# Two-layer graph attention: merged AND, in-place XOR, and for a quarter of the blocks the far sum as a difference of products

**Trace summary.** How to read it: one execution, slowest core, us unless ns; L and a number is a source line. 1 busy time by engine, 2 the same in 40 slices (tenths; PEclk the granted TensorE clock), 3 DMA queues, 4 the chain that set the end, 5 groups by cost and what they waited for, 6 DMA issues and landing times.

```text
span 775.8 us, 23504 instructions
## 1 busy us (share of the span) xinstructions
PE 629.9 (81%) x9936; PEld 538.6 (69%) x9936; DVE 624.7 (81%) x1092; ACT 589.7 (76%) x518; POOL 69.4 (9%) x103
## 2 busy tenths in 40 slices
PE   0827999999999945879996898978889978989860
PEld 0813666666666625878986898978889968988860
DVE  4855465656464456789999999999989999999998
ACT  0778454545454347999998999998999998999841
POOL 0580000000000000000000000000000000030055
PEclk9956999999999967999999999999999999999885
DMA  6723979898988021001010010010010010010022
GB/s 226 302 101 112 391 286 363 319 365 314 368 315 335 16 70 56 2 3 57 3 55 5 3 57 3 3 57 3 3 56 3 3 57 3 3 57 3 2 69 95
DMA packets 20968, 88.08 MB, mean 114 GB/s; under 512 B 2305, under 2 KB 11393, under 8 KB 11393
## 3 DMA queue, kind: packets, MB, share of 16 engines
q1 hardware_dynamic: 19712, 86.06, 29.0%
q10 hardware_dynamic: 1152, 0.49, 0.3%
HBM read 82.28 MB, written 4.26 MB: 112 GB/s over the span
## 4 chain that ended last, share of the span: by engine, by line
PE 40%; DVE 32%; issue 14%; ACT 12%; DMA 2%; POOL 1%; SPq 0%; DVEq 0%; ACTq 0%; POOLq 0%
PE ps L1249 21%; PE ps L1311 11%; DVE arena_a L988 10%; ACT arena_a L656 9%; DVE arena_a L980 4%; PE ps L1214 4%; DVE arena_b L1000 3%; DVE arena_a L971 3%; PE ps L1194 2%; ACT arena_b L604 2%; DMA arena_b<-in_x_dram 2%; DVE arena_b L364 1%; DVE hx L795 1%; POOL bd L493 1%; DVE hT L1114 1%
## 5 line engine op out<-in xcount | busy, mean ns | idle before, releaser
L1311 PE MATMUL ps<-arena_b,arena_a 128*128 128x99 bf16 x8192 | 392.0, 210 | 71.2 <-DVE arena_a L980 37.4
L1311 PEld LDWEIGHTS ps<-arena_b,arena_a 128*128 128x128 fp8e4 x8192 | 381.1, 99 | 82.1 <-issue 80.1
L656 ACT ACTIVATE arena_a<-arena_a,nsj 128x2048 int8<-128x2048 f32 x216 | 413.9, 1993 | 17.2 <-PE ps L1311 14.5
L1249 PE MATMUL ps<-arena_b,adjT 128*128 128x388 bf16 x1024 | 180.5, 333 | 13.3 <-ACT arena_b L604 13.3
L980 DVE TENSOR_TENSOR arena_a<-arena_a,adjT 128x1024 uint32<-128x1024 uint32 x128 | 153.6, 1219 | 18.8 <-ACT arena_a L656 18.7
L1249 PEld LDWEIGHTS ps<-arena_b,adjT 128*128 128x128 fp8e4 x1024 | 99.6, 98 | 84.8 <-ACT arena_b L604 10.5
L988 DVE TENSOR_TENSOR arena_a<-arena_a,adjT 128x1024 uint32<-128x1024 uint32 x128 | 154.6, 1215 | 2.8 <-PE ps L1311 2.8
L557 ACT ACTIVATE adjT<-ps 128x1024 uint16<-128x1024 uint16 x64 | 62.2, 1021 | 95.8 <-PE ps L1214 95.8
L752 DVE TENSOR_SCALAR arena_a<-arena_a 128x2048 fp8e4<-128x2048 int32 x48 | 58.5, 1223 | 11.8 <-DMA arena_a<-in_adj_dram 11.6
L872 DVE RECIPROCAL rstd<-std 128x2 f32<-128x2 f32 x16 | 2.6, 165 | 70.5 <-ACT std L610 70.5
L493 POOL TENSOR_TENSOR bd<-bd,hx 128x128 f32<-128x128 f32 x64 | 31.4, 490 | 239.6 <-ACT hx L627 207.7
(11 more groups left out here) (138 smaller groups left out, 355.6 us busy)
## 6 DMA issues: line engine op xcount, KB each, us to landing
arena_a<-in_adj_dram SPq DMA_DIRECT2D x64, 1024.0 KB, 7.0
arena_a<-si_rows SPq DMA_DIRECT2D x8, 1024.0 KB, 4.7
arena_b<-in_x_dram SPq DMA_DIRECT2D x4, 512.0 KB, 8.4
arena_c<-in_x_dram SPq DMA_DIRECT2D x16, 128.0 KB, 5.2
x_rows<-arena_c SPq DMA_DIRECT2D x16, 128.0 KB, 1.9
arena_a<-x_rows SPq DMA_DIRECT2D x2, 1024.0 KB, 4.9
out_dram<-arena_a SPq DMA_DIRECT2D x8, 256.0 KB, 2.1
arena_b<-in_L_gnn_w_att_dram ACTq DMA_DIRECT2D x1, 128.0 KB, 6.4
```

The lines of the kernel that those rows point to most:

```text
L656: last = nc.scalar.activation(near_i8[u % RING][:, :, p], srow[g], ACT.Sign, scale=-1.0, bias=nsj[:, h, jj * 4 + 2 * k + p:jj * 4 + 2 * k ...
L1249: last = nc.tensor.matmul(ps_l0[s % 2][B % 2], adj_f8[:, J // 2, B * P:(B + 1) * P, J % 2], v0[:, J, :], start=(J == 0), stop=(J == NB - 1))
L1311: ins = nc.tensor.matmul(ps_acc[:, bank, at:at + W1], (far_f8[k] if b else near_f8[(2 * jj + k) % RING])[:, n * P:(n + 1) * P, p], v1[:, 2 ...
```

**Old kernel.**

| what | value |
|---|---|
| median of three runs | 780.98 us |
| the profiled execution's own time | 777.93 us |
| its span | 775.8 us |
| PE busy | 629.9 us (81%) |
| DVE busy | 624.7 us (81%) |
| ACT busy | 589.7 us (76%) |

**Task.**

```python
si = jnp.einsum('nhd,d->nh', h, a1)
sj = jnp.einsum('nhd,d->nh', h, a2)
e = si[:, :, None] + sj.T[None, :, :]
e = jnp.where(e > 0, e, ALPHA * e)            # leaky ReLU
e = jnp.where(adj[:, None, :] > 0, e, NEG_INF)
attn = jax.nn.softmax(e, axis=-1)
out = jnp.einsum('nhm,mhd->nhd', attn, h)
```

**Change tried.** AND is one instruction for a pair of units; XOR overwrites the near buffer, once PE has used it, and comes after the AND of the next pair; the ring holds four pairs. PE multiplies near(jj) and then far(jj - 1). In pairs 1, 2, 4 and 6 the second unit has no XOR: its near blocks are multiplied by 198 columns (the near features, and the far features negated, added to the far sum), and the adjacency codes themselves by the far features. A small DVE instruction makes the negated features once per head and such pair. DVE takes a comparison in seven pairs, not five. Several small tensors share memory, and gamma and beta are loaded later.

```diff
-        DVE_PAIRS = (1, 3, 5, 6, 7)
+        DVE_PAIRS = (1, 2, 3, 4, 5, 6, 7)
+        TAKEN_PAIRS = (1, 2, 4, 6)
...
             nc.vector.tensor_tensor(dst[:, :, 2, :], prod, dst[:, :, 1, :], ALU.subtract).then_inc(v1_made, 1)
+            if c in TAKEN_PAIRS:
+                dve.wait_ge(v1_made, h * NCH + c + 1)
+                at = group_at[c]
+                nc.vector.tensor_scalar(v1[:, at + 2 * CH:at + 2 * CH + 2], v1[:, at + 5:at + 9:2],
+                                        -1.0, None, ALU.mult).then_inc(v1_taken, 1)
...
-                if u >= RING:
-                    act.wait_ge(q_used, u - RING + 3)
-                    act.wait_ge(rest_made, u - RING + 3)
+                if pair >= RING:
+                    act.wait_ge(far_used, pair - RING + 1)
...
-                nc.vector.tensor_tensor(near_u32[u % RING], near_u32[u % RING], adjacency(g, jj, k),
-                                        ALU.bitwise_and).then_inc(q_made, 1)
...
-                nc.vector.tensor_tensor(far_u32[k], near_u32[u % RING], adjacency(g, jj, k), ALU.bitwise_xor)\
-                    .then_inc(rest_made, 1)
+                both = pair_u32[pair % RING][:, ks]
+                nc.vector.tensor_tensor(both, both, adjacency(g, jj, ks), ALU.bitwise_and)\
+                    .then_inc(near_made, ks.stop - ks.start)
+
+            def keep_far(h, g, jj):
+
+                pair = (2 * h + g) * PAIRS + jj
+                dve.wait_ge(near_used, pair + 1)
+                ks = slice(0, 1) if jj in TAKEN_PAIRS else slice(0, 2)
+                both = pair_u32[pair % RING][:, ks]
+                nc.vector.tensor_tensor(both, both, adjacency(g, jj, ks), ALU.bitwise_xor).then_inc(far_made, 1)
...
+                if jj > 0:
+                    keep_far(h, g, jj - 1)
+                else:
+                    keep_far(*before, PAIRS - 1)
                     sums(*before)
...
+                if taken and far:
+                    stationary = adj_f8[:, 2 * jj + 1, g * HALF + n * P:g * HALF + (n + 1) * P, p]
+                else:
+                    stationary = pair_f8[(g * PAIRS + jj) % RING][:, k, rows, p]
+                if taken and not far:
+                    step = 4 - p
+                    moving = v1[:, group:group + 2 * step].rearrange("q (a e) s c -> q a e (s c)", e=step)[:, :, 0]
+                    to = ps_acc[:, bank, at:at + 2 * W1].rearrange("q (a c) -> q a c", a=2)
+                else:
+                    moving = v1[:, group + far].rearrange("q s c -> q (s c)")
+                    to = ps_acc[:, bank, at + far * W1:at + far * W1 + W1]
...
             with pe.Fori(0, HEADS) as h:
                 for g in range(2):
...
+                    for jj in range(PAIRS):
+                        near_products(h, g, jj)
+                        if jj > 0:
+                            far_products(h, g, jj - 1)
+                    far_products(h, g, PAIRS - 1)
```

More of the change, by code:

```diff
@@ L99, in gnn_two_layers @@
         RING = 4
[L100 to L104, removed]
-        PRODS = 4
-        arena_b = sb("arena_b", [P, NB * W0 * 2], u8)
+        V0_BYTES = NB * W0 * 2
+        PRODS = 4
+        PAIRS = NT // 2
+        TAKEN_PAIRS = (1, 2, 4, 6)
+        CH = 4
+        NCH = NB // CH
+        GROUPS = 2 * NB + 2 * len(TAKEN_PAIRS)
+        group_at = [c * 2 * CH + 2 * len([jj for jj in TAKEN_PAIRS if jj < c]) for c in range(NCH)]
+        arena_b = sb("arena_b", [P, V0_BYTES + GB * DH * 4], u8)
         v0 = part(arena_b, 0, [NB, W0], bf16)
@@ L116, in gnn_two_layers @@
         by_a1 = part(arena_b, 22528, [2, HEADS, DH], f32)
[L117 to L124, removed]
+        v1 = part(arena_b, 0, [GROUPS, 3, C1], bf16)
+        v1_bytes = GROUPS * W1 * 2
+        ring_b = arena_b[:, v1_bytes:v1_bytes + 8192]
+        res = part(arena_b, v1_bytes + 8192, [GB, 2, C1], f32)
+        xb = part(arena_b, V0_BYTES, [2, 2, D], f32)
+        pair_bytes = [arena_a[:, 16384 + n * 8192:24576 + n * 8192] for n in range(RING - 1)] + [ring_b]
+        pair_i8 = [v.bitcast(i8).rearrange("p (k i b) -> p k i b", k=2, b=2) for v in pair_bytes]
+        pair_u32 = [v.bitcast(u32).rearrange("p (k w) -> p k w", k=2) for v in pair_bytes]
+        pair_f8 = [v.bitcast(f8).rearrange("p (k i b) -> p k i b", k=2, b=2) for v in pair_bytes]
         arena_d = sb("arena_d", [P, 2 * E0 * 4], u8)
@@ L133, in gnn_two_layers @@
         ones = sb("ones", [P, P], f32)
-        wx1 = sb("wx1", [P, E1], f32)
-        hsum0 = sb("hsum0", [P, D], f32)
+        wx1_hsum0 = sb("wx1_hsum0", [P, E1 + D], f32)
+        wx1, hsum0 = wx1_hsum0[:, 0:E1], wx1_hsum0[:, E1:E1 + D]
         hsum1 = sb("hsum1", [P, HEADS, C1], f32)
[L137 to L141, removed]
+        gam_bet = sb("gam_bet", [P, 2 * CH * C1], f32)
+        gam, bet = gam_bet[:, 0:D], gam_bet[:, D:2 * D]
+        agg_prod = sb("agg_prod", [P, 2 * CH * C1], f32)
+        agg = agg_prod[:, 0:2 * C0].rearrange("p (k c) -> p k c", k=2)
+        cent_hT = sb("cent_hT", [P, 4, D], f32)
+        cent, hT = cent_hT[:, 0:2, :], cent_hT[:, 2:4, :]
+        prods = [v.rearrange("p (j b c) -> p j b c", b=2, c=C1)
+                 for v in (gam_bet[:, :], agg_prod[:, :], wx1_hsum0[:, 0:2 * CH * C1],
+                           cent_hT[:, :, :].rearrange("p k d -> p (k d)")[:, 0:2 * CH * C1])]
         stats = sb("stats", [P, 2, 6], f32)
@@ L248, in gnn_two_layers @@
         cmp_dve = sem("cmp_dve")
[L249 to L252, removed]
+        nsj_made = sem("nsj_made")
+        hsum1_done = sem("hsum1_done")
+        near_made = sem("near_made")
+        far_made = sem("far_made")
+        near_used = sem("near_used")
+        far_used = sem("far_used")
+        v1_taken = sem("v1_taken")
         bank_done = sem("bank_done")
@@ L340, in v1_chunk @@
             prod4 = prods[(h * NCH + c) % PRODS]
-            dst = v1[:, js].rearrange("p j b s c -> p (j b) s c")
+            dst = v1[:, group_at[c]:group_at[c] + 2 * CH]
             return prod4, prod4.rearrange("p j b c -> p (j b) c"), dst, js
@@ L348, in v1_product @@
                 dve.wait_ge(v1_made, m - PRODS + 1)
+            elif m == PRODS - 1:
+                dve.wait_ge(exps_made, 4)
             bd_h = bd[:, h, js, :]
@@ L369, in v1_high @@
             if h > 0:
-                act.wait_ge(rest_used, (h - 1) * (2 * NU) + NU + (c + 1) * (CH // 2) + 2)
+                act.wait_ge(far_used, (2 * h - 1) * PAIRS + c + 1)
             nc.scalar.activation(dst[:, :, 0, :], prod, ACT.Copy).then_inc(v1_hi, 1)
@@ L451, in _ @@
                     rows(h, g)
+            sp.wait_ge(v1_made, HEADS * NCH)
+            for to, vector in ((gam, gamma), (bet, beta)):
+                sp.dma_start(to, vector.partition_broadcast(P)).then_inc(gb_in, 16)
             for u in range(2):
@@ L647, in compare_unit @@
             def compare_unit(h, g, jj, k):
[L649 to L653 removed]
+                pair = (2 * h + g) * PAIRS + jj
+                if pair >= RING:
+                    act.wait_ge(far_used, pair - RING + 1)
+                else:
+                    act.wait_ge(nsj_made, 1)
                 both = k == 0 or jj not in DVE_PAIRS
@@ L656, in compare_unit @@
                     last = nc.scalar.activation(
-                        near_i8[u % RING][:, :, p], srow[g], ACT.Sign, scale=-1.0,
+                        pair_i8[pair % RING][:, k, :, p], srow[g], ACT.Sign, scale=-1.0,
                         bias=nsj[:, h, jj * 4 + 2 * k + p:jj * 4 + 2 * k + p + 1])
@@ L666, in _ @@
             act.wait_ge(bexp_in, 1)
-            act.wait_ge(rest_used, 2)
+            act.wait_ge(hsum1_done, 2)
             for k, slope in enumerate((1.0, SLOPE)):
@@ L929, in _ @@
             flatten_si(1)
-            nc.vector.tensor_scalar(nsj[:, :, :], sj, -1.0, None, ALU.mult).then_inc(q_made, 2)
-            nc.vector.memset(small[:, 15:16], 0.0).then_inc(rest_made, 2)
-            dve.wait_ge(q_made, 2)
+            nc.vector.tensor_scalar(nsj[:, :, :], sj, -1.0, None, ALU.mult).then_inc(nsj_made, 1)
+            dve.wait_ge(nsj_made, 1)
             dve.wait_ge(tr_pe, 1)
@@ L956, in _, with adjacency @@
             nc.vector.tensor_tensor(t_b, t_b, row_max, ALU.subtract).then_inc(aexp_in, 1)
-            dve.wait_ge(rest_used, 2)
+            dve.wait_ge(hsum1_done, 2)
             nc.vector.tensor_copy(hsum1[:, :, 0:DH], ps[:, 5 * BANK:5 * BANK + D]
                                   .rearrange("p (h d) -> p h d", d=DH)).then_inc(bank_read, BANKS)
-            def adjacency(g, jj, k):
-                return adj_u32[:, jj * 2 + k, g * (HALF // 2):(g + 1) * (HALF // 2)]
+            def adjacency(g, jj, ks):
+                return adj_u32[:, jj * 2:jj * 2 + 2, g * (HALF // 2):(g + 1) * (HALF // 2)][:, ks]
@@ L966, in compare_last @@
             def compare_last(h, g, jj):
[L967 to L971, removed]
+                pair = (2 * h + g) * PAIRS + jj
+                if pair >= RING:
+                    dve.wait_ge(far_used, pair - RING + 1)
```

(97 more changed lines are left out.)

10 lines of the change are left out of this document (removed).

**Outcome.** Change in run time: +1.3%.

The changed kernel takes 789.31 us (788.86 to 791.27) against 780.90 us for the kernel before, measured in turn on one chip: a ratio of 1.0128, 95% interval 1.0087 to 1.0170 (the two medians alone give 1.0108). Its profiled execution spans 789.5 us, against 775.8 us; it took 791.27 us, the longest of the four, and that of the kernel before 777.93, so the spans lie 13.7 us apart where the medians lie 8.4.

What follows compares the result with a forecast made beforehand. PE was to become the limit at about 55 us a pass, gaining 1 us from 56.0, 8 us in all, against some 3 us lost once at the end: 774 us, 8 times in 10 between 762 and 788 us.

Steps and rivals of the forecast that it cites:

- Merging ANDs and XORs: On DVE in the second layer's passes: merging the remaining ANDs and XORs saves fixed cost, estimated at 0.8 us a pass.
- PE's waits: At a pass's end, for the last XOR and bank sums: about 1 us, less gaps already in busy time.
- PE's load: PE's work in a second-layer pass rises from 49.0 to 54.6 us, using up the 7.0 us it idled.
- 44 had been forecast: On PE, 99 more columns cost about 44 ns a product; 128 such products a pass add 5.6 us.
- DVE's work: In a second-layer pass, DVE's work falls by about 2.7 us net, to 53.3 us a pass.
- the forecast's sum: DVE a pass: 4.7 us saved on XORs, 0.8 by merging; two comparisons cost 2 x 1.2, negated features about 0.4.
- The slower ending: PE keeps most waits for XOR and whole-pair ANDs: 3 us left, pass 57.5 us, kernel about 793; slower had chance 0.27.
- 8 were forecast: Over the second layer's eight passes: a gain of 1 us a pass, 8 us in all, before some 3 us lost at the end.

**Why the prediction was wrong.**

The main cause: the AND of two units in one instruction. It saves no time on DVE and makes both DVE and PE wait for a whole pair. With only the AND split again, everything else of the change kept, the kernel takes 769.18 us instead of 789.31, a ratio of 0.987 (0.984 to 0.990) to the kernel before, where the changed kernel has 1.013. Half of the 20 us is DVE's side and half PE's: with the split on DVE alone, PE still waiting for both ANDs, it takes 779.31 us.

- *Merging ANDs and XORs was booked as a gain of 0.8 us of DVE's time a pass.* This step failed, and for the AND in its sign. Two separate ANDs hold DVE for 2.27 us, one merged for 2.21: 0.06 us saved each. But the merged AND can start only when the last comparison of both units is there, and then has its whole length to run. Where DVE makes that comparison itself, in seven of eight pairs, the merged AND follows it after 1.42 us and the first of two separate ones after 1.19; with the ANDs it is 3.63 us against 3.46, so 0.17 us lost. Where ACT makes it, in the first pair of the next pass, the AND lies just ahead of the pass's end and has 2.29 us to run, where of two separate ones only the second is left, 1.23. Split on DVE alone, seven passes take 10.6 us less than merged, 1.5 us a pass. In a pass in which the clock never fell, 55.14 us became 53.78, and 1.1 of these 1.4 us lie behind that last AND. How the two losses share the others, above all in the last pass and in those behind a loop's end, where three or more of DVE's own comparisons lie on the chain of waits, was not measured by a run.
- *PE's waits were put at about 1 us a pass.* This step failed too. PE idles 33.2 / 7 = 4.7 us (402.57 us for seven passes, PE busy 369.38): 3.2 us in waits for ANDs and XORs, and 1.6 at the ends of its loop, for which the trace names no cause. PE now gets near blocks by the pair, and only when both are made; behind the bank sums it stands idle for about 2.4 us for that AND, and 1.16 us when it may start after the first half. The far products come after the near products of the next pair, so PE holds no other work for that time. With the AND split on DVE alone PE's idle time in seven passes falls from 33.2 to 25.5 us, and with the hand-over to PE by unit as well to 19.8.
- *PE's load was 49.0 us a pass and was to rise by 5.6 to 54.6.* The direction was right, the size was not: it rose from 48.75 to 52.77. With the wide products cut to 99 columns, which leaves out part of the far sums, PE is busy for 48.18 us a pass; so the columns cost 4.6 us, or 35.9 ns for each of 128 products, where 44 had been forecast. PE's load alone was not the cause. Beside the merged AND the columns do cost time: without them the kernel took 777.09 us, a ratio of 0.998 (0.9956 to 1.0003). But without any of them, with all XORs made and five comparisons on DVE as before, the merged AND and the order of the change took 788.56 us; and with the AND split the kernel is faster than before with all the columns in it.
- *DVE's work was to fall by 2.7 us.* It fell by 1.7 (54.35 to 52.63), near the 1.9 that the forecast's sum gives without its 0.8 for merging. None of it reached the time, because DVE went from 1.2 us of idle time in a pass to 4.9.
- *The slower ending was named,* with the wait of the near products for the AND of a whole pair, 3 us of waits, a pass of 57.5 us and 793 us, and slower was given a chance of 0.27. The wait was the right one. That a pass took just 57.5 us is luck in part: PE's load came out 1.8 us below the forecast (52.8 for 54.6) and its idle time 1.7 above (4.7 for 3). The kernel of the forecast, in which leaving XORs out pays and PE's columns cost, is the one with the AND split: it takes 769.18 us where the kernel before took 780.42 beside it, a gain of 11.2 us where 8 were forecast. There the left-out XORs, the wide products and DVE's two more comparisons are worth 1.2% (ratios 0.999 without them, 0.987 with them); beside the merged AND they are worth nothing that these runs resolve (1.014 and 1.013).

The Trainium skill (Perfetto Trace Analysis, section Optimizing Scalar/DVE Operations) says that DVE has some 60 ns of overhead per instruction on SBUF in engine-busy time, and that grouping can improve throughput where the engine is saturated. The trace agrees with the 60 ns: 0.06 us per merged pair. It does not bear out the second half here: the engine was busy 54.35 of 55.6 us, and grouping made the kernel slower, by what it did to the waits.

PE's granted clock fell to 0.50 behind its wait for the AND (2.38 and 2.45 us) in two passes; such a pass took 56.7 us, one with a wait of 2.45 us and no fall 55.1 to 56.0. With products by zeros in that wait the clock stayed at 1.00, and the four passes that begin so took 3 us less in all; the kernel took 786.96 us, which the intervals do not tell from 789.31. So the fall, where it comes, follows from the wait and adds to it, a lesser part of the 13.5 us by which seven passes grew.

**What to carry to other kernels.**

Merging two instructions of a producer saves its fixed cost, here 0.06 us, and coarsens the hand-off. Count what the merged one must now wait for, how much of it is still to run when the last of that is there, and when its reader can start. An engine that has no other work in its queue can pay such a wait in full: here, with DVE's comparison moved ahead of the bank sums, PE's wait became 1.1 us shorter in one pass, and so did the pass. So a change that both coarsens a hand-off and loads the reader should be tried in parts. If all engines idle a little after a change, look for the loop of waits that links them, not for the busiest engine.

**What the hardware showed that was not expected.**

Two instructions of DVE in a row overlap by some 0.09 us when they are independent (1.28 us long, the next starts after 1.19); when the second needs the first, it starts 0.14 us after the first has ended. That 0.23 us is too small to show among the waits. It comes seven times a pass, but in three of the seven passes of the changed kernel, those that neither begin behind a loop's end nor are the last, only the first of them lies on the chain of waits.

PE's clock did not always fall behind the same wait. Of the four passes of the changed kernel that begin with it, two have a mean granted clock of 0.97 (in both, 3 us soon behind the wait run at 0.50 to 0.51) and two of 1.00, and one of the two falls came behind the shortest of the four waits, 2.38 us. The first 3 us behind the wait of 2.45 us in the last of them:

```profile
712.40:715.40 3.00, 2.94 (x50) 2.97 (x51) 3.00 (x3) 2.94 (x2) 0.00 (x0) 1.00 0.00 0
```

The Trainium skill (TensorE: Matmul & The Clock Gate, Part 1: The HAM clock gate) says that the clock has only the two levels 1.2 and 2.4 GHz, and that idling takes it to the lower one. The windows agree with the levels: 0.50 and 1.00, and means between where a window holds both.

At each end of PE's loop over the heads the trace shows 3.4 to 3.9 us in which PE waits for nothing that is recorded. With the loop written out PE works there and waits 3.45 us for the merged AND soon after instead; the three passes are 1.0 to 2.2 us shorter, and the changed kernel takes 783.71 us. Behind the first two of the loop ends, where the clock's mean is 0.97 in both kernels, it is 1.0 to 1.2 us.
